# Folded weights in one attention stage, one metadata store in the routing stage, a new order in a third, and all loops written out

**Profile.** The page is one execution under the profiler, slowest core; times in us unless marked ns, Lnnn a source line. Parts: engine busy times, 40 slices in busy tenths (PEclk is TensorE's granted clock), DMA queues, the critical chain, the costliest instruction groups (busy, mean ns, idle before and its releaser), DMA issues. The chain is left out here.

```text
span 5590.7 us, 100571 instructions
## 1 busy us (share of the span) xinstructions
PE 4988.9 (89%) x32588; PEld 3916.0 (70%) x32588; DVE 3221.9 (58%) x9783; ACT 1888.5 (34%) x3986; POOL 1767.2 (32%) x2213
## 2 busy tenths in 40 slices
PE   7888859997988969996999699999999977999978
PEld 4555548886976758885666488878878854777845
DVE  5666658775533333313888377777777763544444
ACT  2333313333432322322555243333333323222224
POOL 2111114442213343313544022222222220566522
PEclk9999979998998889998999799999999989999989
DMA  1100011112321122222222110011000008222223
GB/s 40 32 28 28 22 38 46 49 49 70 113 84 34 42 68 67 66 65 67 69 72 65 66 33 28 29 29 33 27 27 29 29 14 276 85 90 90 77 88 107
DMA packets 321098, 331.84 MB, mean 59 GB/s; under 512 B 65797, under 2 KB 289002, under 8 KB 317706
## 3 DMA queue, kind: packets, MB, share of 16 engines
q1 hardware_dynamic: 307466, 302.60, 17.4%
q0 software_dynamic: 13312, 25.25, 1.9%
HBM read 234.72 MB, written 93.03 MB: 59 GB/s over the span
## 5 line engine op out<-in xcount | busy, mean ns | idle before, releaser
L2512 PE MATMUL fa_h<-fa_xnT,fa_w 128*128 128x256 f32 x2048 | 491.1, 386 | 0.0
L2524 PE MATMUL fa_y<-fa_w,fa_hT 128*128 128x256 f32 x2048 | 462.5, 379 | 0.0
L2524 PEld LDWEIGHTS fa_y<-fa_w,fa_hT 128*128 128x128 f32 x2048 | 386.8, 190 | 76.6 <-issue 26.1
L2512 PEld LDWEIGHTS fa_h<-fa_xnT,fa_w 128*128 128x128 f32 x2048 | 390.0, 193 | 52.8 <-ACT fa_hT L2391 0.3
L2391 ACT ACTIVATE fa_hT<-fa_h,fa_b 128x256 f32<-128x256 f32 x512 | 215.0, 471 | 519.3 <-PE fa_h L2512 423.6
L420 DVE TENSOR_REDUCE a_mx<-a_score 128x16 f32<-128x1920 f32 x128 | 276.1, 2157 | 158.9 <-PE a_score L594 158.9
L1001 PE MATMUL f_c_ps<-f_hs,f_diag 128*128 128x256 f32 x1536 | 355.1, 384 | 11.8 <-DVE f_hs L869 9.0
L1001 PEld LDWEIGHTS f_c_ps<-f_hs,f_diag 128*128 128x128 f32 x1536 | 284.3, 190 | 62.0 <-issue 15.9
L527 ACT ACTIVATE a_pT<-a_score 120x2048 f32<-120x2048 f32 x128 | 240.4, 1878 | 184.3 <-PE a_score L651 125.9
L1535 PE MATMUL r_h<-r_xnT,r_rw 128*128 128x256 f32 x1024 | 283.0, 432 | 0.7 <-ACT r_xnT L1485 0.7
L135 POOL TENSOR_SCALAR a_rs<-a_mv 128x2 f32<-128x2 f32 x96 | 21.2, 221 | 724.1 <-DVE a_mv L129 724.0
(11 more groups left out here) (459 smaller groups left out, 11211.5 us busy)
## 6 DMA issues: line engine op xcount, KB each, us to landing
cv_toep<-kernels SPq DMA_DIRECT2D x16, 2048.0 KB, 9.4
x<-a_xo SPq DMA_DIRECT2D x96, 256.0 KB, 3.2
f_xb<-x SPq DMA_DIRECT2D x64, 256.0 KB, 2.8
f_xres<-x SPq DMA_DIRECT2D x64, 256.0 KB, 2.8
a_xb<-x SPq DMA_DIRECT2D x64, 256.0 KB, 3.5
e_w<-in_L_ffn_ew SPq DMA_DIRECT2D x16, 1024.0 KB, 7.0
a_cb<-in_ctx SPq DMA_DIRECT2D x96, 90.0 KB, 3.0
a_xb<-in_x SPq DMA_DIRECT2D x32, 256.0 KB, 3.1
```

What stands on the lines that cost most here:

```text
L2512: last = pe.matmul(h_ps[j % 2][:, c, :], w1[:, e, k, f:f + P], xnT[it.p][:, k, :], start=k == 0, stop=k == KD - 1)
L2524: last = pe.matmul(bank[:, t * D:(t + 1) * D], hT[e % 2][:, k, t * P:(t + 1) * P], w2[:, e, k, :], start=k == 0, stop=k == KE - 1)
```

**Timings so far.**

| what | value |
|---|---|
| median of 3 runs | 5588.3 us (5583.16 to 5591.88) |
| the profiled execution's own time | 5593.68 us |
| its span in the trace | 5590.7 us |
| instructions | 100571 |
| TensorE matmul busy | 4988.9 us (89%) |
| TensorE weight load busy | 3916.0 us (70%) |
| VectorE busy | 3221.9 us (58%) |
| ScalarE busy | 1888.5 us (34%) |
| GpSimd busy | 1767.2 us (32%) |
| instructions loaded by DMA, queues q8 and q14 | 2.72 and 1.26 MB |

**Reference program.**

```python
def _L1_xattn_ref(q, k, Wq, Wk, Wv, Wo):
    query = q @ Wq.T
    key_p = k @ Wk.T
    value = k @ Wv.T
    sim = jnp.einsum('bqd,bkd->bqk', query, key_p)
    mean = jnp.mean(sim, axis=(1, 2), keepdims=True)
    var = jnp.var(sim, axis=(1, 2), keepdims=True)
    sim = (sim - mean) * jax.lax.rsqrt(var + EPS)
    attn = jax.nn.softmax(sim, axis=-1)
    out = jnp.einsum('bqk,bkd->bqd', attn, value)
    return out @ Wo.T

def _L1_ffn_ref(x, rw1, rb1, rw2, rb2, ew1, eb1, ew2, eb2):
    logits = jax.nn.relu(x @ rw1 + rb1) @ rw2 + rb2
    vals, ids = jax.lax.top_k(logits, K)
    probs = jax.nn.softmax(vals, axis=-1)
    m = jax.nn.one_hot(ids_f, E, dtype=jnp.int32)
    pos = jnp.cumsum(m, axis=0) - 1
    pos_tok = jnp.take_along_axis(pos, ids_f[:, None], axis=1)[:, 0]
    keep = (pos_tok < CAP).astype(x.dtype)
    ...

x = x + L0_xattn(norm(x), ctx); x = x + L0_ffn(norm(x))
x = x + L1_xattn(norm(x), ctx); x = x + L1_ffn(norm(x))
x = x + L2_xattn(norm(x), ctx); x = x + L2_ffn(norm(x))
x = x + L3_xattn(norm(x), ctx); x = x + L3_ffn(norm(x))
```

**Patch.** In a1, Wk is multiplied by Wq, and Wv by Wo, once at the start; a batch's context is projected by these, the scores are taken straight from the turned rows, and the probabilities times the projected context are the output. The scores and the output have two PSUM banks each, the steps of all engines a new order and new lags, and the score scale's steps are split. In r, the metadata of all batches stays in SBUF and is stored once at the end; five counting products become two; VectorE and ScalarE have a new order. In fa, the large weights are loaded at batch 1, and two engines have a new order. In `pipeline` the loop is gone: every slot of every stage on every engine is written out. The host lays out the a1 weights otherwise. The diff, cut:

```diff
@@ -61,14 +61,7 @@
             if not isinstance(t, int) or 0 <= t - lag < n:
                 step(It(t - lag, j - lag, rounds, n, unroll))
-    first = min(-(-(depth + history) // unroll), n // unroll)
-    for t in range(first * unroll):
-        slot(t, t // unroll, t % unroll)
-    if first < n // unroll:
-        with eng.Fori(first, n // unroll) as rounds:
-            for j in range(unroll):
-                slot(rounds * unroll + j, rounds, j)
-    for t in range(n, n + depth):
+    for t in range(n + depth):
         slot(t, t // unroll, t % unroll)
...
-    wq, wk, wv, wo = (st.sb(n, s) for n, s in (("wq", [P, KD, D]), ("wk", [CP, 2, D]), ("wv", [CP, 2, D]), ("wo", [P, KD, D])))
+    wq, wk, wv, wo = (st.sb(n, [P, KD, c]) for n, c in (("wq", D), ("wk", DC), ("wv", DC), ("wo", D)))
+    qk, vo = st.sb("qk", [CP, 2, D]), st.sb("vo", [CP, 2, D])
...
-    t_ps, q_ps, kv_ps, s_ps, m_ps, p_ps, o_ps, y_ps = (st.ps(n, [P, 512]) for n in ("t", "q", "kv", "s", "m", "p", "o", "y"))
...
+    t_ps, gu_ps, m_ps, p_ps = (st.ps(n, [P, 512]) for n in ("t", "gu", "m", "p"))
+    s_ps, y_ps = ([st.ps(f"{n}{p}", [P, 512]) for p in two] for n in ("s", "y"))
...
+    sched = dict(unroll=4, history=4)
...
...
+                pool.wait_ge(spread, SPR * (it.i + 1))
+                if it.reused():
+                    pool.wait_ge(exp_ready, 2 * it.i - 2)
                 inverse_root(pool, Chain(pool, root_ready, it.i, 2), var[it.p][:], root[it.p][:], const)
-            pipeline(pool, B, DEPTH, [(5, score_root), (1, roots_of)])
+            pipeline(pool, B, DEPTH, [(6, score_root), (1, roots_of)], **sched)
         @block.vector
         def _(dve):
...
+                p = it.p
                 dve.wait_ge(root_ready, 2 * it.i + 2)
                 if it.reused():
                     dve.wait_ge(exp_ready, 2 * it.i - 2)
-                c.add(dve.tensor_scalar(shift[p][:], mx[p][:], root[p][:], -1.0, ALU.mult, ALU.mult))
-                c.add(dve.tensor_copy(var[p][:], root[p][:]))
+                dve.tensor_scalar(shift[p][:], mx[p][:], root[p][:], -1.0, ALU.mult, ALU.mult).then_inc(shifted, 1)
             def reciprocal(it):
                 dve.wait_ge(exp_ready, 2 * it.i + 2)
...
                                                     xres[it.p][:, t, :], ALU.mult, ALU.add)
                 last.then_inc(y_ready, 1)
-            pipeline(dve, B, DEPTH, [(8, y_out), (6, reciprocal), (5, score_moments), (2, norm), (5, score_spread), (1, norm_stats)])
+            pipeline(dve, B, DEPTH, [(6, score_spread), (1, norm_stats), (5, score_moments), (6, score_shift), (8, y_out), (2, norm),
+                                     (7, reciprocal)], **sched)
         @block.scalar
         def _(act):
+            for n, (out, bank) in enumerate(((qk, s_ps), (vo, y_ps))):
+                act.wait_ge(folded, n + 1)
+                for half in two:
+                    act.copy(out[:, half, :], bank[half][0:CP, 0:D]).then_inc(fold_out, 1)
+
             def leave(out, bank, done, ready, used, per=1):
                 def step(it):
@@ -1176,28 +1186,38 @@
                     act.copy(out[it.p][:], bank).then_inc(ready, 1)
                 return step
+            def u_out(it):
+                act.wait_ge(gu_done, it.i + 1)
+                if it.reused(4):
+                    act.wait_ge(y_done, it.i - 3)
+                act.copy(u[it.at][:], gu_ps[0:SK, 256:512]).then_inc(u_ready, 1)
+
             def exps(it):
                 p = it.p
-                act.wait_ge(spread, SPR * (it.i + 1))
...
-            chunks = lambda bank: bank[:].rearrange("p (k s) -> p k s", k=KD)
             pipeline(act, B, DEPTH, [
-                (4, leave(kT, kv_ps[:, 0:KD * SK].rearrange("p (k s) -> p k s", k=KD), kv_done, k_ready, s_done)),
-                (7, leave(oT, chunks(o_ps), o_done, oT_ready, y_done)),
-                (3, leave(xnT, chunks(t_ps), x_turned, xT_ready, q_done)),
-                (6, leave(prT, p_ps[0:SK, 0:TL * P].rearrange("p (t q) -> p t q", t=TL), p_turned, pT_ready, o_done)),
-                (4, leave(qT, chunks(q_ps), q_done, q_ready, s_done)), (5, exps),
-                (4, leave(v, kv_ps[0:SK, 256:512], kv_done, v_ready, o_done))])
+                (3, leave(xnT, t_ps[:].rearrange("p (k s) -> p k s", k=KD), x_turned, xT_ready, s_done)),
+                (7, leave(prT, p_ps[0:SK, 0:TL * P].rearrange("p (t q) -> p t q", t=TL), p_turned, pT_ready, y_done)),
+                (6, exps), (4, leave(g, gu_ps[:, 0:KD * SK].rearrange("p (k s) -> p k s", k=KD), gu_done, g_ready, s_done)),
+                (4, u_out)], **sched)
         @block.tensor
         def _(pe):
             pe.wait_ge(weights, 64)
+
+            for left, right, bank in ((wk, wq, s_ps), (wv, wo, y_ps)):
+                for half in two:
+                    for k in range(KD):
+                        last = pe.matmul(bank[half][0:CP, 0:D], left[:, k, half * CP:(half + 1) * CP], right[:, k, :], start=k == 0, stop=k == KD - 1)
+                last.then_inc(folded, 1)
+            pe.wait_ge(fold_out, 4)
             def turn_x(it):
                 pe.wait_ge(xn_ready, it.i + 1)
...
-            def project_q(it):
-                pe.wait_ge(xT_ready, it.i + 1)
-                if it.reused(1):
-                    pe.wait_ge(q_ready, it.i)
-                for m in range(KD):
-                    for k in range(KD):
-                        last = pe.matmul(q_ps[:, m * S:(m + 1) * S], wq[:, k, m * P:(m + 1) * P], xnT[it.p][:, k, :],
-                                         start=k == 0, stop=k == KD - 1)
-                last.then_inc(q_done, 1)
-
-            def project_kv(it):
...
                 pe.wait_ge(c_in[it.p], 16 * (it.h + 1))
                 if it.reused(1):
-                    pe.wait_ge(k_ready, it.i)
-                    pe.wait_ge(v_ready, it.i)
+                    pe.wait_ge(g_ready, it.i)
+                    pe.wait_ge(u_ready, it.i)
                 for m in range(KD):
                     for k in range(2):
-                        pe.matmul(kv_ps[:, m * SK:(m + 1) * SK], wk[:, k, m * P:(m + 1) * P], cb[it.p][:, k, :],
+                        pe.matmul(gu_ps[:, m * SK:(m + 1) * SK], qk[:, k, m * P:(m + 1) * P], cb[it.p][:, k, :],
                                   start=k == 0, stop=k == 1)
                 for k in range(2):
-                    last = pe.matmul(kv_ps[0:SK, 256:512], cb[it.p][:, k, :], wv[:, k, :], start=k == 0, stop=k == 1)
-                last.then_inc(kv_done, 1)
+                    last = pe.matmul(gu_ps[0:SK, 256:512], cb[it.p][:, k, :], vo[:, k, :], start=k == 0, stop=k == 1)
+                last.then_inc(gu_done, 1)
             def scores(it):
-                pe.wait_ge(q_ready, it.i + 1)
-                pe.wait_ge(k_ready, it.i + 1)
-                if it.reused(1):
-                    pe.wait_ge(exp_ready, 2 * it.i)
+                pe.wait_ge(xT_ready, it.i + 1)
+                pe.wait_ge(g_ready, it.i + 1)
+                if it.reused():
+                    pe.wait_ge(exp_ready, 2 * it.i - 2)
                 for t in range(TL):
                     for k in range(KD):
-                        last = pe.matmul(s_ps[:, t * SK:(t + 1) * SK], qT[it.p][:, k, t * P:(t + 1) * P], kT[it.p][:, k, :],
+                        last = pe.matmul(s_ps[it.p][:, t * SK:(t + 1) * SK], xnT[it.p][:, k, t * P:(t + 1) * P], g[it.p][:, k, :],
                                          start=k == 0, stop=k == KD - 1)
                 last.then_inc(s_done, 1)
@@ -1259,27 +1269,14 @@
             def attend(it):
                 pe.wait_ge(pT_ready, it.i + 1)
-                pe.wait_ge(v_ready, it.i + 1)
-                if it.reused(1):
-                    pe.wait_ge(oT_ready, it.i)
-                for m in range(KD):
-                    last = pe.matmul(o_ps[:, m * S:(m + 1) * S], v[it.p][:, m * P:(m + 1) * P],
-                                     prT[it.p][:].rearrange("p t q -> p (t q)"), start=True, stop=True)
-                last.then_inc(o_done, 1)
-
-            def project_o(it):
-                pe.wait_ge(oT_ready, it.i + 1)
-                if it.reused(1):
-                    pe.wait_ge(y_ready, it.i)
-                for t in range(TL):
-                    for k in range(KD):
-                        last = pe.matmul(y_ps[:, t * D:(t + 1) * D], oT[it.p][:, k, t * P:(t + 1) * P], wo[:, k, :],
-                                         start=k == 0, stop=k == KD - 1)
+                pe.wait_ge(u_ready, it.i + 1)
+                if it.reused():
+                    pe.wait_ge(y_ready, it.i - 1)
+                for t in range(TL):
+                    last = pe.matmul(y_ps[it.p][:, t * D:(t + 1) * D], prT[it.p][:, t, :], u[it.at][:], start=True, stop=True)
                 last.then_inc(y_done, 1)
-            pipeline(pe, B, DEPTH, [
-                (8, project_o), (3, turn_x), (7, attend), (5, scores), (4, project_kv), (5, sum_moments), (6, turn_p),
-                (4, project_q)])
```

(117 more changed lines are left out.)

5 lines of the change are left out of this document (3 added, 2 removed).

**After the run.** The kernel now needs 3.3% less time.

The changed kernel took 5409.82 us (median of 4 runs, 5400.91 to 5412.39), the kernel before beside it 5590.09 us: a ratio of 0.9673 (95% interval 0.9654 to 0.9692), 180 us less.

What follows compares the result with a forecast made beforehand. TensorE was taken to bound a1, with VectorE next; stages end in barriers, so savings add: 50 (a1) + 55 (r) + 3 (fa) + 5 (loops) = 113 us off 5588, giving 5475 us, range 5410 to 5535.

Steps and rivals of the forecast that it cites:

- the routing stage's own edits: In r, one store, select first and two counting products take 12.4 us a batch to about 10.7: 55 us less.
- Writing the loops out should give little: All stages: written-out loops save 5 us, as m runs 429 instructions in 100 us both straight and looped.
- a1, 50 us: In a1, folded weights cut TensorE to about 4.2 us a batch; some 26 batches save 2 us each: 50 us.
- The estimate of 5.5 to 6 us for VectorE: In a1, VectorE is next after TensorE: 4.5 us busy a batch, 5.5 to 6 with short waits.
- fa, 3 us from its new order: In fa, TensorE is busy nine tenths or more of nearly every slice, so reordering gives 3 us.
- The slower end, straight programs that come too late: Engines get longer straight programs too late; nine stages losing 20 us each would give 5655 us; slower had chance 0.05.

**Why the prediction was right in direction and wrong in size.**

The forecast was 5475 us with a range from 5410 to 5535: 50 us from the attention stage a1, 55 from the routing stage r, 3 from fa, 5 from writing out the loops. Measured were 5409.82 us, 0.2 us below the range and 180 us less than before, where 113 were foreseen. The terms were off in both directions: stage by stage, a1 gave 38 us less than its term and everything else 107 us more. That the total still came out at the range's edge is partly luck.

- **Main cause of the outcome: the routing stage's own edits.** The step said 12.4 us a batch, from a stretch of 90 us, would become about 10.7, some waits left. The stage went from 462.2 to 375.1 us, 87 and not 55; with the loops put back it is just as short (369.0 us). VectorE's wait of 169.0 us for the metadata stores is gone, and most batches take 9.4 us with TensorE busy 90 us of 90 at full clock. The mechanism was right; this term of the sum was mis-sized, because the stretch was better than the stage: past the first few, the old batches took 11.3 to 18.2 us, 13.1 in the mean of all, and almost no wait stayed in most of the new ones, 10.1 in the mean. By the traces the counting products take 18.2 us of TensorE in place of 49.2, its other products some 36 us less as the granted clock rose from 0.85 to 0.91, and its idle time is 20 us less. The edits (one store, the new order, two products for five) were not run one by one, so how much the store and the order gave each stays open.
- **"Writing the loops out should give little", 5 us: this step failed.** It was read off one stage, m, whose looped and straight parts run at one pace, 429 instructions in 100 us each. That is true of m and of a1, whose loop bodies are short. It is not true where a body is long: there instructions are loaded again at each branch, and the engine stands still. In a0 TensorE's body has 1645 instructions, and its branch back took 3.66 us against 0.21 us elsewhere; each of four such branches cost 6 to 8 us. In fa VectorE's body has 490, and VectorE idled 45.7 us behind the branches with nothing to wait for. The loops written out in the old kernel and nothing else gave 70 us (a ratio of 0.9874), on top of the other changes still 53 us. That the length does it is shown for TensorE: doubling fa's loop body, to about 1750 instructions, raised its branch from 0.21 us to 3.4 to 3.9 us. For VectorE it is shown that the idling comes with the loop and goes with it; the length was not varied below 490 in that stage. That instructions are loaded again is in the traces: in the kernel before, 36 packets of 16384 bytes of instructions start during a0's loop and 60 of 8192 bytes during fa's, one of them at each stall, and none or next to none (2 in r) in the loops of the other stages. For which engine a packet is, the traces do not say. The Trainium skill ("Runtime: NRT & Kernel Launch", section "Instruction fetch mechanics") states that a taken branch whose target is no longer in the window that the engine holds forces a fetch before execution goes on. The measurements agree: a packet starts 1.0 to 1.4 us after each of a0's four branches began, and the branch ends only behind it. The same section of the Trainium skill gives TensorE room for 2048 instructions. Here a body of 1645 already stalled, while 1407 did not.
- **a1, 50 us: this step failed in the other direction.** It said that TensorE's work falls from 7.8 to about 4.2 us a batch and VectorE then bounds at 5.5 to 6. TensorE's work did fall, but the stage gave 12.4 us. VectorE waited 92.0 us for the load of x, because that load has two buffers, the norm two batches back must free one, and it stands last in its engine's order, behind a context load that waits for TensorE (131.1 us in all). With four buffers for the rows and the load placed first, the stage went from 261.6 to 187.2 us, at 4.90 us a batch, and the kernel from 5394.2 to 5320.0 us; four buffers with the order kept left the kernel where it was (ratio 0.9669 against 0.9668), with 59.1 us of the wait left. The new order alone, with two buffers, was not tried. The sum compared engines' busy times and never asked when a transfer could start once the old limit was lifted. The estimate of 5.5 to 6 us for VectorE was too high as well, as 4.90 us a batch was reached.
- **fa, 3 us from its new order.** In the kernel with its loops kept, a2 and fa together took 22 us less with fa's own edits: one of VectorE's two idle times behind the branch went with them (21.9 us in the stage were left of 45.7). With the loops written out there is nothing left to hide: a2 and fa together are 1994.9 us with the edits and 1996.1 us without. So beside written-out loops the edits are worth next to nothing, and writing out alone gives 40 of the 41.5 us measured there.
- **The slower end, straight programs that come too late:** it did not show. 5.77 MB of instructions were loaded in place of 3.98, and the stages with short bodies were no slower (m 607.0 us against 609.3).

In sum, by stages: all but a1 and r gave 83 us where 8 were foreseen, mostly the loops of a0 and fa; r gave 32 us more, a1 38 us less. That is 69 us, and the kernel came out 67 us further down than its forecast of minus 113.

**What to carry to other kernels.**

Ask of each loop how long its body is on each engine, and look at the branch's own duration and at idle time "issue" right behind it, stage by stage: one stage with short bodies says nothing about another with long ones. When a change takes the busiest engine out of the way, look for what starts the next transfer: the buffer's release and what stands ahead of it in the issuing engine's order can be the new limit, and curing one of them can leave the time as it was. A saving measured beside another that cures the same stall (here fa's order and its loops) must not be added to it.

**What was not expected of the hardware.**

TensorE's branch back took 0.21 us with bodies of 196 to 1407 instructions, and 3.3 to 3.9 us with 1645 and about 1750. VectorE's branch itself always took about 0.06 us, yet behind it VectorE idled 2.2 us and once more 2.4 us in a body of 490 instructions. So on TensorE the stall stands inside the branch, and on VectorE behind it, as idle time "issue":

```profile
3556.36 0.75 DVE L125 BATCH_NORM_STATS2 fa_st<-fa_xo 128x6 f32<-128x256 f32 x2 [2.24 <-issue]
...
3559.51 0.25 DVE L129 BATCH_NORM_AGGREGATE fa_mv<-fa_st 128x2 f32<-128x6 f32 x2 [2.40 <-issue]
```

Behind the branch at 3553.33 us the trace has packets of instructions on q14 at 3554.46 and 3557.48 us, 0.3 and 0.4 us into these two idle times.

And the clock follows the waiting: stretches of a1 ran at a granted clock of 0.84 while its load came late and at 1.00 once it came early.
